# Moving a layer's normalisation to another engine and re-spacing late transposes in an eight-graph stack

**Profiler page.** The page is one execution under the profiler, slowest core; times in us unless marked ns, Lnnn a source line. Parts: engine busy times, 40 slices in busy tenths (PEclk is TensorE's granted clock), DMA queues, the critical chain, the costliest instruction groups (busy, mean ns, idle before and its releaser), DMA issues.

```text
span 2328.2 us, 30232 instructions
## 1 busy us (share of the span) xinstructions
PE 2155.7 (93%) x10473; PEld 1214.9 (52%) x10520; DVE 1885.6 (81%) x3883; ACT 1300.1 (56%) x1642; POOL 735.7 (32%) x601
## 2 busy tenths in 40 slices
PE   6899988999889998899988999889998899988998
PEld 5258542584426844268442684427744277432863
DVE  2999689995899958999589895898858888699874
ACT  6677246771477715767057661667616675166750
POOL 1800338003370034700356003650036401373022
PEclk9999999999999999999999999999999999999999
DMA  7620565206652066420764207632176222661000
GB/s 272 229 37 1 91 211 178 37 1 100 219 161 37 1 107 232 141 37 1 131 229 121 37 5 145 236 95 37 16 159 235 70 37 33 167 231 32 1 1 10
DMA packets 567531, 239.88 MB, mean 103 GB/s; under 512 B 539990, under 2 KB 540884, under 8 KB 553428
## 3 DMA queue, kind: packets, MB, share of 16 engines
q1 hardware_dynamic: 567380, 237.95, 39.6%
HBM read 233.57 MB, written 18.87 MB: 108 GB/s over the span
## 4 chain that ended last, share of the span: by engine, by line
PE 60%; DVE 26%; issue 6%; POOL 3%; ACT 2%; DMA 2%; POOLq 0%; DVEq 0%
PE ps L539 20%; DVE work L1014 11%; PE ps L551 10%; PE ps L553 10%; PE ps L552 10%; DVE work L990 6%; DVE adjT L1005 3%; PE ps L655 3%; PE ps L565 2%; POOL rstd L1275 2%; DMA rows<-in_adj 2%; PE ps L643 1%; PE ps L575 1%; DVE xa L983 1%; PE ps L501 1%
## 5 line engine op out<-in xcount | busy, mean ns | idle before, releaser
L1146 DVE TENSOR_TENSOR adj_lo<-adjT,adj_hi 128x1024 fp32r<-128x1024 f32 x512 | 614.1, 1223 | 70.7 <-PE ps L553 35.9
L859 ACT ACTIVATE adj_hi<-adjT 128x1024 fp32r<-128x1024 f32 x512 | 541.0, 1060 | 171.4 <-PE ps L553 171.4
L1275 POOL TENSOR_TENSOR rstd<-var,neghalf 128x4 f32<-128x4 f32 (+1 forms) x136 | 139.6, 1027 | 1437.7 <-DVE var L977 1350.1
L551 PE MATMUL ps<-adj_hi,msg_hi 128*128 128x512 f32 x1024 | 408.8, 399 | 1.0
L553 PE MATMUL ps<-adj_hi,msg_lo 128*128 128x512 f32 x1024 | 399.1, 390 | 0.0
L552 PE MATMUL ps<-adj_lo,msg_hi 128*128 128x512 f32 x1024 | 398.9, 390 | 0.0
L788 ACT ACTIVATE ps<-ps 128x1024 f32<-128x1024 f32 x256 | 259.1, 1015 | 165.4 <-PE ps L515 165.3
L1014 DVE SCALAR_TENSOR_TENSOR work<-ps,work 128x1024 f32<-128x1024 f32 x256 | 305.8, 1222 | 25.4 <-ACT ps L788 18.1
L1291 POOL TENSOR_TENSOR work<-rows,adjT 128x1024 f32<-128x1024 f32 x128 | 305.6, 2387 | 51.4 <-DMA rows<-in_adj 43.3
L833 ACT ACTIVATE work<-ps 128x512 f32<-128x512 f32 x96 | 57.2, 596 | 472.2 <-PE ps L539 409.4
L575 PE MATMUL ps<-work,xs 128*64 128x512 f32 x1024 | 260.3, 610 | 8.9 <-ACT xs L808 8.9
(11 more groups left out here) (101 smaller groups left out, 2332.7 us busy)
## 6 DMA issues: line engine op xcount, KB each, us to landing
rows<-in_adj SPq DMA_DIRECT2D x108, 1024.0 KB, 4.9
rows<-in_adj SPq DMA_DIRECT2D x80, 512.0 KB, 5.7
rows<-in_adj SPq DMA_DIRECT2D x112, 256.0 KB, 4.6
relaid<-in_adj SPq DMA_DIRECT2D x56, 256.0 KB, 5.1
rows<-relaid SPq DMA_DIRECT2D x14, 768.0 KB, 4.3
work<-in_adj SPq DMA_DIRECT2D x28, 256.0 KB, 4.3
xa<-in_x SPq DMA_DIRECT2D x32, 128.0 KB, 2.5
half_sums<-work SPq DMA_DIRECT2D x256, 0.5 KB, 2.1
```

The lines of the kernel that those rows point to most:

```text
L551: pe.matmul(ps[:, g, :], msg_hi[:, k, :], adj_hi[:, h, o, :], start=(k == 0), stop=False)
L859: act.activation(adj_hi[:, n % HI_SLOTS, :, :], piece(n), ACT.Copy).then_inc(hi_ready, 1)
L1146: dve.tensor_sub(adj_lo[:, n % LO_SLOTS, :, :], piece(n), adj_hi[:, n % HI_SLOTS, :, :].bitcast(fp32)).then_inc(lo_ready, 1)
L1275: pool.tensor_tensor(dst, base, neghalf[:, 0:cols], ALU.pow).then_inc(done, 1)
```

**Old kernel.**

- median of 3 runs: 2332.92 us (2332.76 to 2336.24)
- profiled execution: 2329.95 us, its span 2328.2 us
- TensorE (PE) busy: 2155.7 us (93%)
- VectorE (DVE) busy: 1885.6 us (81%)
- ScalarE (ACT) busy: 1300.1 us (56%)
- GpSimd (POOL) busy: 735.7 us (32%)
- chain that ended last: PE 60%, DVE 26%, issue 6%, POOL 3%, ACT 2%, DMA 2%
- granted TensorE clock: 0.98

**Computes.**

```python
# layer 0: symmetrised, weighed by a sigmoid, scaled by degrees
Ws = 0.5 * (W + swapaxes(W, -1, -2)); K = Ws * sigmoid(U @ U.T)
d = rsqrt(maximum(K.sum(-1), 1e-12))
L0 = w_scale * einsum('bnm,bmc->bnc', K * d[:, :, None] * d[:, None, :], x)
# layer 1: three products adj @ (h W + b) with relu (hidden 128), then Wout
# layer 2: (adj @ x / column sums) @ W_neighbors + x @ W_self + bias
# layer 3: relu(norm(adj + eye) @ (x @ kernel))
x = layernorm(x + L0(x)); x = layernorm(x + L1(x))
x = layernorm(x + L2(x)); x = layernorm(x + L3(x))
# layernorm(x) = (x - mean) / sqrt(var + 1e-5)
```

**Modification.** Layer 3's sums are now formed in `xb` itself. VectorE writes only a shift, -mean x rstd, per node (in the place of the variance), and ScalarE normalises in place with one activation per node tile, scale `rstd` and bias `shift`: groups 0 and 1 among the flipped rows, group 2 ahead of the last four, group 3 behind tile 10 of the next graph's layer 0 (or at the end for the last graph), and its store follows the loads of the rows. VectorE weighs the second half of tile 0 before its addition for tile 1, and GpSimd's addition for tile 1 comes right behind VectorE's first addition for tile 0, ahead of group 3's power. The 18 late units are spaced anew.

```diff
--- before.py
+++ after.py
@@ -72,7 +72,7 @@
              for I in T_ORDER for h in range(2)]
     LATE = [(I, at) for I in range(T - 1, T - SLOTS - 1, -1) for at in range(0, LEFT[I], G)] + \
         [(I, at) for I in range(T - SLOTS - 1, SPLIT, -1) for at in range(LEFT[I] - G, -1, -G)]
-    LATE_AT = [(0, 0), (2, 3), (1, 2)] + [(1, 1)] * 4 + [(1, 0)] * 2 + [(0, 0)] * (T - 9)
+    LATE_AT = [(0, 2)] + [(1, 1)] * 7 + [(1, 0)] * 2 + [(0, 0)] * (T - 10)
     HI_SLOTS, LO_SLOTS = 4, 3
     TILES = NG * T // 2
     MSG_AFTER = [[None, None, None, 2], [TILES // 2 + 2, TILES // 2 + 6, 2, 4]]
@@ -80,6 +80,7 @@
     POOL_COLS = 1024
     ACT_COLS = 10
 
+    LAST_NORM_AT = 10
     OUT_AFTER, SUM_AFTER, VAR_AFTER, NORM_AFTER = (18, 20), 21, 22, 25
 
     L3_ORDER = [(0, 0), (1, 0), (2, 0), (0, 1), (1, 1), (3, 0), (2, 1), (3, 1)]
@@ -147,6 +148,7 @@
         moments = sb("moments", [P, T, 2])
         var = sb("var", [P, T])
         rstd = sb("rstd", [P, T])
+        shift = var
         xs = sb("xs", [P, 2, C])
 
         hT = work[:, 0, :]
@@ -233,6 +235,8 @@
         ys_ready = sem("ys_ready")
         var_ready = sem("var_ready")
         rstd_ready = sem("rstd_ready")
+        shift_ready = sem("shift_ready")
+        first_added = sem("first_added")
         x_ready = sem("x_ready")
         dve_step = sem("dve_step")
         stored = sem("stored")
@@ -433,6 +437,8 @@
             def batch(b, last):
                 for J in range(T - SLOTS - 1, -1, -1):
                     load_K(b, J)
+                if b:
+                    store(b - 1, NG - 1)
                 if not last:
                     load_extra(b + 1)
                 for g in range(NG):
@@ -462,7 +468,7 @@
                     for I in T_ORDER[SPLIT + 1:NT]:
                         load_T(b + 1, I)
                     load_lefts(b + 1)
-                for g in range(NG):
+                for g in range(NG if last else NG - 1):
                     store(b, g)
 
             for b in range(B):
@@ -797,6 +803,14 @@
 
             def batch(b, is_last):
 
+                def norm_L3(b, g):
+
+                    act.wait_ge(shift_ready, b * NG + (g + 1))
+                    for t in range(g * G, (g + 1) * G):
+                        last = act.activation(xb[:, t, :], xb[:, t, :], ACT.Identity, bias=shift[:, t:t + 1],
+                                              scale=rstd[:, t:t + 1])
+                    last.then_inc(x_ready, 1)
+
                 def scale_features(i):
 
                     J = T - 1 - i
@@ -821,6 +835,8 @@
                     for _ in range(behind_it):
                         keep_late(b, unit)
                         unit += 1
+                    if b and i == LAST_NORM_AT:
+                        norm_L3(b - 1, NG - 1)
                 scale_features(T - 1)
                 act.wait_ge(l0_done, b + 1)
                 act.wait_ge(k_used, b * T + T - 1)
@@ -908,15 +924,24 @@
                     keep_agg(ACC_L2, g, g)
 
                 for g in range(NG):
-                    if not is_last:
-                        for n in ((), (), range(FIRST, SLOTS * 2), range(SLOTS * 2, FIRST_BARE))[g]:
+                    if g == NG - 1 and not is_last:
+                        for n in range(FIRST, FIRST + 2):
                             keep_row(b + 1, n)
-                        if g == NG - 1:
-                            sigmoid(b + 1, 0, 0)
+                        norm_L3(b, 0)
+                        for n in range(FIRST + 2, FIRST_BARE):
+                            keep_row(b + 1, n)
+                        norm_L3(b, 1)
+                        sigmoid(b + 1, 0, 0)
                     if g >= 2:
                         act.wait_ge(post_done, b * X_ALL + (X_L3 + g - 1))
                     keep_agg(ACC_L3, g, g % 3)
-                if not is_last:
+                if is_last:
+                    norm_L3(b, 0)
+                    norm_L3(b, 1)
+                norm_L3(b, 2)
+                if is_last:
+                    norm_L3(b, NG - 1)
+                else:
                     for n in range(FIRST_BARE, NT):
                         keep_row(b + 1, n)
 
@@ -1020,7 +1045,7 @@
                     dve.wait_ge(row_turned, b * len(TURNED))
                 dve.wait_ge(row_loaded[K_slot(T - 1)], K_loaded(b, T - 1))
                 dve.wait_ge(adjT_ready, b * N1 + 2 * (NT - SLOTS))
-                add_columns(0, POOL_COLS, (T - SLOTS) * P)
+                add_columns(0, POOL_COLS, (T - SLOTS) * P).then_inc(first_added, 1)
                 dve.wait_ge(pool_added, b * T + 1)
                 weigh(b, 0, 0)
 
@@ -1041,7 +1066,6 @@
                 dve.memset(xo[:, :, C - 1:C], 1.0)
                 add_columns(0, (T - SLOTS) * P, N).then_inc(dve_added, 1)
                 restart()
-                add_row(1)
                 for i in range(T):
                     J = T - 1 - i
                     dve.wait_ge(dve_added, b * T + (i + 1))
@@ -1052,7 +1076,9 @@
                     dve.wait_ge(k_ready, b * 2 * T + (2 * i + 2))
                     dve.tensor_scalar(deg[:, J:J + 1], kpart[:, J, 0:1], kpart[:, J, 1:2], DEG_EPS,
                                       ALU.add, ALU.max).then_inc(deg_ready, 1)
-                    if i >= 1 and i + 1 < T:
+                    if b and i == 0:
+                        shift_L3(b - 1, NG - 1)
+                    if i + 1 < T:
                         add_row(i + 1)
                 dve.wait_ge(d_ready, b * T + T)
                 if b == 0:
@@ -1232,10 +1258,28 @@
                     if g == NG - 1 and not is_last:
                         begin_first_tile(b + 1)
                     sum_L3(b, g, result, seen, grp)
-                    variance(yv[g % 2])
+                    variance_L3(g)
                     if g < 2 and not is_last:
                         turn_row(b + 1, (EXTRA, SPLIT)[g])
-                    normalise(b, X_L3, g, xb, yv)
+                    if g < NG - 1 or is_last:
+                        shift_L3(b, g)
+
+            def variance_L3(g):
+                lo, hi = g * G, (g + 1) * G
+                for t in range(lo, hi):
+                    last = dve.bn_stats(stats[:, t, :], xb[:, t, :])
+                link(last)
+                for t in range(lo, hi):
+                    last = dve.bn_aggr(moments[:, t, :], stats[:, t, :])
+                link(last)
+                dve.tensor_scalar(var[:, lo:hi], moments[:, lo:hi, 1], LN_EPS, None, ALU.add).then_inc(var_ready, 1)
+
+            def shift_L3(b, g):
+
+                lo, hi = g * G, (g + 1) * G
+                dve.wait_ge(rstd_ready, b * X_ALL + (X_L3 + g + 1))
+                dve.scalar_tensor_tensor(shift[:, lo:hi], moments[:, lo:hi, 0], -1.0, rstd[:, lo:hi],
+                                         ALU.mult, ALU.mult).then_inc(shift_ready, 1)
 
             def sum_L1(b, g, result, seen):
                 r = result(X_L1, g, 4 + g % 2)
@@ -1252,7 +1296,8 @@
                 r = result(X_L3, g, 3)
                 dve.tensor_mul(yv[g % 2], r, over(grp(dinv, g))).then_inc(post_read, 1)
                 seen(X_L3, g)
-                link(dve.scalar_tensor_tensor(yv[g % 2], yv[g % 2], 0.0, xb[:, g * G:(g + 1) * G, :], ALU.max, ALU.add))
+                mine = xb[:, g * G:(g + 1) * G, :]
+                link(dve.scalar_tensor_tensor(mine, yv[g % 2], 0.0, mine, ALU.max, ALU.add))
 
             dve.wait_ge(u_flipped, 2 * NG)
             begin_first_tile(0)
@@ -1297,13 +1342,12 @@
                     pool.wait_ge(row_turned, b * len(TURNED))
                 pool.wait_ge(adjT_ready, b * N1 + T)
                 add_row(b, 0)
+                pool.wait_ge(first_added, b + 1)
+                pool.wait_ge(adjT_ready, b * N1 + 2 * (NT - SLOTS + 1))
+                add_row(b, 1)
 
             def batch(b, is_last):
 
-                pool.wait_ge(adjT_ready, b * N1 + 2 * (NT - SLOTS + 1))
-                if b:
-                    pool.wait_ge(x_ready, b * X_ALL)
-                add_row(b, 1)
                 for i in range(T):
                     J = T - 1 - i
                     pool.wait_ge(deg_ready, b * T + (i + 1))
@@ -1362,7 +1406,8 @@
                 for g in range(NG):
                     if g == NG - 1 and not is_last:
                         begin_first_tile(b + 1)
-                    norm(X_L3, g)
+                    pool.wait_ge(var_ready, b * X_ALL + (X_L3 + g + 1))
+                    power(rstd[:, g * G:(g + 1) * G], var[:, g * G:(g + 1) * G], G, rstd_ready)
 
             pool.wait_ge(u_split, 1)
             begin_first_tile(0)
```

**Forecast.** VectorE, weighing tiles, was taken as the bound at the seven passages. 7 x 5.6 saved less 8 x 2.3 lost gives 21 us, plus 2 to 3 us in the first graph: 2310 us, range 2300 to 2326.

**Outcome.** The kernel needs nearly the same time, 0.4% more.

| | before | after |
|---|---|---|
| median | 2332.92 us (2332.76 to 2338.64, 5 runs) | 2344.79 us (2340.67 to 2347.26, 5 runs) |
| span of the profiled execution | 2328.2 us | 2338.9 us |
| VectorE busy | 1885.6 us | 1851.8 us |
| ScalarE busy | 1300.1 us | 1343.3 us |
| granted TensorE clock, mean | 0.98 | 0.977 |

The ratio is 1.004, its 95% interval 1.0025 to 1.0055: the changed kernel is slower, by about 12 us or 0.4%, a small step but outside the spread of its runs. VectorE lost 34 us of work and the kernel still became longer.

The account below looks back on a forecast made before the run.

Parts of the forecast that it names:

- 5.6 us saved at each passage: At the seven passages between graphs: 3.5 us from normalisation and tile 1's addition, 2.1 us from tiles 2 and 3.
- about 2.3 us lost at tile 8: At tile 8, all eight graphs: GpSimd's addition waits for unit 15 and starts at the loop's turn, costing about 2.3 us.
- The crowding at tiles 2 and 3: At each passage, tiles 2 and 3 took 9.8 us against 7.6 for two loops; even late flips save 2.1 us.
- the first graph's crowded tiles: In the first graph, which has no passage before it: 2 to 3 us gained at its own crowded tiles.
- The rival in the prediction: Delayed flips eat the passage's 3.5 us, tile 8's stall grows to 3.5: 13 us lost, 2346 us; chance of slower 0.07.

**Why the prediction was wrong.**

The forecast was 2310 us, a gain of 21 to 24 us, with a range of 2300 to 2326; the time rose from 2332.9 to 2344.8 us, ratio 1.004 (1.0025 to 1.0055).

**The main cause.** The change lost 25 us inside layer 0 and saved only 14 us between the graphs, of 39 forecast. The loss comes from the new spacing: it puts the late flip units 14 and 15, four transposed blocks each, at tile 7 instead of tile 6, and the additions for tile 8 need them. GpSimd stands idle for 2.2 us (2.4 in one graph) until ScalarE has copied unit 15, and VectorE waits 2.3 us (2.65 in that graph) for GpSimd. The step from tile 7 to tile 8 grew from 3.8 us to 6.1 (6.4 in one graph), 18.2 us in eight graphs, and TensorE's idle time there was followed by a stretch at half the granted clock that slowed tile 10, 6.7 us more. With the first 16 units done by tile 6, and all else of the change kept, both losses vanish and the kernel took 2319.3 us (0.9935 of before); with the new spacing alone put into the kernel before, it took 2348.3 us (1.0052).

**The step that failed: 5.6 us saved at each passage.** At each of the seven passages from one graph to the next, the forecast saved 3.5 us because a normalisation leaves VectorE and the addition for tile 1 becomes short, and 2.1 us because tiles 2 and 3 are no longer crowded with late units. The changed kernel saved 2.0 us, on average 0.6 up to tile 1 and 1.4 at tiles 2 and 3. The forecast counted the normalisation that leaves VectorE, 3.01 us long behind GpSimd's addition, and gave the shift that takes its place no time at all. The shift, -mean x rstd for 128x4 nodes, stands in the same place behind the same addition and took 2.30 us in every passage, where its like elsewhere take 0.12 to 0.16. On ScalarE the normalisation of group 2 waits for it, the copies of the last four flipped rows stand behind that normalisation, and VectorE's addition for the rest of the next graph's tile 0, and the sigmoid for it, wait for the last copy; TensorE, idle for 3.46 us meanwhile, flipped those rows partly at half clock. The forecast put that delay near 2 us; against the kernel before the copies began 4.1 us later (6.94 us after the sum of group 2 instead of 2.81). With GpSimd's addition held back until the shift was written (0.16 us), the passages saved 5.7 us each and the kernel took 2318.7 us; with the normalisation moved behind the copies they saved 5.8 us and the kernel took 2310.6 us. The 5.6 us were there; the order of one short instruction took all but 2.0 of them.

The Trainium skill, page "SBUF — State Buffer", section "Who interferes with whom", says that a VectorE instruction with two inputs in SBUF contends with a GpSimd instruction that reads SBUF, and that the order of issue decides which of the two waits, not the shape of the operation. The trace agrees: the shift (inputs `moments` and `rstd`) ended at 902.30 us, the addition that had begun 0.07 us ahead of it at 902.28. That the one behind is blocked for the whole length of the other the section says of VectorE's two-port modes; here it is the trace that shows it for two inputs.

**The step that held: about 2.3 us lost at tile 8.** The forecast had seen that GpSimd's addition for tile 8 would wait for unit 15 and start only as VectorE's loop turns. It was 18.2 us in eight graphs against 18 forecast. Reading which tile's addition waits for which unit, and comparing the end of a copy with the turn of the loop, was enough for this. In a trace where the unit is still early enough, it is no wait at all and can't be seen.

**The step that was missing: what the stall does to the clock.** The loss went on behind tile 8. In the graph whose rows are shown, TensorE was granted 0.50 of its clock after 2.79 us of idleness, a tile's product took 3.05 us instead of 1.94, and the sigmoids for tile 10 came late. That the clock and not the stall makes tile 10 slow is shown within one run: with the shift ahead of GpSimd's addition the stall was in all eight graphs, the lower clock in four, and those four alone had 8.4 to 8.6 us from tile 8 to tile 10, the others 7.7. The Trainium skill, page "TensorE: Matmul & The Clock Gate", section "Part 1: The HAM clock gate", says that TensorE falls to 1.2 GHz when it has been idle; the trace agrees where it fell, but after the same 2.44 us of idleness it fell in some graphs and not in others.

**The crowding at tiles 2 and 3.** At the passage that the forecast was read from, its 2.1 us came: 7.65 us instead of 9.8. But only about 1.1 of the 2.1 were the late units, since the first graph of the kernel before took 8.73 us there with the same spacing at full clock; the rest came with a clock of 0.50 after 7.06 us of TensorE's idleness. Three of the seven passages of the changed kernel kept about 1 us, the three whose clock was 0.60 to 0.66 behind tile 1. The 2 to 3 us that the forecast added for the first graph's crowded tiles were about 1 us: tiles 2 and 3 took 7.67 us there instead of 8.73. What the new order of tiles 0 and 1 is worth by itself no run shows.

**The rival in the prediction.** The strongest way to the other side was told as 2.1 us saved at the passage, because delayed flips eat the other 3.5, 3.5 lost behind tile 7, and 2346 us. The measured terms are 2.0 and 3.1, and the time 2344.8. The delayed flips were right. That the sums agree so closely is in part luck: the stall itself stayed at 2.3, and the other 0.8 is the clock, which the rival did not name. Its chance was put far too low, since the forecast gave the small instruction behind which everything queued no duration of its own.

**What to carry to other kernels.**

When work is taken off an engine, price what takes its place at the same position, not by its size: a 128x4 instruction behind another engine's long addition lasted as long as that addition, and an in-order queue hands the delay on to all that stands behind it. When fill-in work is spread more evenly, look for the consumer that needs the last of it, and compare that unit's new end with the time at which the consumer starts now. A stall in a loop on VectorE should be priced with what it does to TensorE's clock: here that added a third to it (0.8 us to 2.3). And before slow steps are put down to crowded work, read the granted clock over them.

**What the runs showed of the hardware that was not expected.**

The length of VectorE's shift is set by GpSimd: 2.30 us when GpSimd's addition began 0.07 us ahead of it, 0.16 us when the addition came behind it, for the same 128x4 elements. And the granted clock need not repeat from graph to graph. The stall ahead of tile 8, with 2.43 to 2.79 us of TensorE's idleness, was followed by a clock of 0.50 to 0.65 in eight graphs of eight in the changed kernel, in four of eight with the shift ahead of the addition, in six with the new spacing alone and in three with group 2's normalisation moved behind the last rows. In all 21 the two steps to tile 10 took 8.28 to 8.58 us, in the other 11 they took 7.67 to 7.69.
